# Causal attention and a routed MoE on one core: the padding, the words and the first stage reordered, the third batch's choice inside the last batch

## The chip, the cores and the metric

One Trainium2 chip, one of its cores. The metric is the time of one execution on the device in microseconds. The engines are named TensorE (PE in the profile), VectorE (DVE), ScalarE (ACT), GpSimd (POOL) and SyncE (SP).

## The reference

Input x is 4 batches of 512 rows of 256 values, all in float32. One layer of causal attention with one head and one layer of experts, each behind a layer norm and with its input added:

```python
x = x + attn(layernorm(x), Wq, Wk, Wv)        # softmax over the causal scores / 16
x = x + ffn(layernorm(x))
# ffn: shared = swiglu(x, wg_s, wu_s, wd_s) * 0.1           (inner width 256)
affinity = sigmoid(x @ centroids.T)                          # 16 experts
_, top_idx = top_k(affinity + gate_bias, 2)
weights = top_aff / (top_aff.sum(-1, keepdims=True) + 1e-9)
# routed = sum over the two chosen experts of weight * swiglu(x, wg[e], wu[e], wd[e])   (inner width 128)
```

## The kernel before

**Precision.** Every matrix product is made of three products on operands split into a high and a low part (`split3`, lines 277 to 281). A high part is a copy by ScalarE, a low part the difference, by VectorE (`sub`, line 759, for activations) or by GpSimd (`weights_lo`, line 444, for the weights). So each operand passes ScalarE and then VectorE or GpSimd before TensorE takes it.

**Stages.** Each engine has one hand-written program in order; semaphores tie them together. First come constants, the first norm and the product A of the transposed Wq and Wk. Then `batch` runs for the four batches of 512 rows: queries, values, four score tiles (`scores`), their softmax (`row_max`, `exps`), transposes of the probabilities (`probsT`), the attention sums (`attend`, `attended`). The experts of batch b - 1 are handled inside batch b: `rows_T` and `logits_T` make the affinities, `gates` their exp, `choose` (line 802) picks two experts of a row and leaves `hot_b`, TensorE's `rank` counts in it, `weigh` makes the weights, `take_ranks` and `place` the slot of each row in its expert's list. GpSimd's `name_rows` and `send_rows` scatter the rows into the lists in DRAM (`expert_rows`). The last batch and its experts follow behind the loop, beside the shared expert (`gate`, `up`, `shared_down`).

Then 47 tiles of 128 rows run through a pipeline (`pipelined`, line 267): SyncE loads a tile of a list (line 357), TensorE transposes it (line 1316), makes gate, up and down, ScalarE scales the result (line 711), and GpSimd scatters it to `expert_out` (line 508). Last, the two results of each row are added and stored.

**Around the change.**

- SyncE's queue (lines 304 to 351) is one list in order. `load_weights(n)` loads the parts of weight n (two shared halves, then 16 experts) into one of four raw buffers, two of which lie in the tile `rows`; a buffer is free when `w_lo_done` says that its last user is split. ScalarE makes the high parts at fixed places of its program (`weights_hi`): in batch 0 weight 7 right behind the normalized rows of the next batch (line 634) and ahead of `exps(3)`.
- The fill (line 346) writes one tile of padding rows at the head of each expert's list, from `padding`, a part of `rows`; it stands behind the load of weight 6. `filled` is waited for in `name_rows`, `copy_rows` and before the tile loads.
- `keep_x2T(b)` (line 331) stores the transposed rows of batches 0 and 1; `rows_T` of batch b waits for `kept` before it overwrites them (line 617).
- `rows_free` says that a batch's rows have been sent; `copy_rows` (line 555) waits for it, and GpSimd gives it in `free_rows`, behind `rsqrt`.
- GpSimd's first `rsqrt` (line 479) stands behind all constants; TensorE's first transposes (line 1077) wait for `consts`, the last of them. ScalarE copies the transposed Wq and Wk out of PSUM (line 660).
- In the last batch VectorE runs `choose(2)` behind `batch_stats`, with the shift of the new rows in its middle (`midway`).
- The table of tiles: TensorE's product of sums (line 1293) stands behind `shared_down(1)`; VectorE copies three parts of it out; TensorE reads twelve words into registers (`take_word`), then come `shared_down(2)` and six filler products (`stay_awake`, line 1097).

Of the kernel before, what the change touches and what calls it, by code (L numbers as in the profile page):

```python
# [5 lines left out]
P = 128  # L6
# [10 lines left out]
LN_EPS = 1e-5  # L17
# [9 lines left out]
def block_causal_attention_and_moe(  # L27
# [37 lines left out]
    with ctx:  # L65
# [11 lines left out]
        padding = rows[:, 0, BT - 1, :]  # L77
# [132 lines left out]
        consts = sem("consts"); table_consts_done = sem("table_consts_done")  # L210
# [94 lines left out]
        def _(sp):  # L305
# [37 lines left out]
            for n in range(3, 7):  # L343
                load_weights(n)
# [3 lines left out]
            for n in range(7, WEIGHTS):  # L348
                load_weights(n)
# [32 lines left out]
        def _(pool):  # L382
# [9 lines left out]
            def make_padding(rows_):  # L392
# [6 lines left out]
                                 pattern=[[-1, P]], channel_multiplier=1))  # L399
            step(g.memset(minus_half[:], -0.5))  # L400
# [9 lines left out]
            make_padding(padding)  # L410
            step(g.iota(lane_u[:], pattern=[[0, 1]], base=0, channel_multiplier=1))
# [24 lines left out]
            def rsqrt(nth, tiles, mean_var, plus_eps, rs, mv_ready, added, ready):  # L436

                n = tiles.stop - tiles.start
                pool.wait_ge(mv_ready, nth + 1)
                g.tensor_scalar(plus_eps[:, tiles], mean_var[:, tiles, 1], LN_EPS, None, ALU.add).then_inc(added, 1)  # L440
                pool.wait_ge(added, nth + 1)
                g.tensor_tensor(rs[:, tiles], plus_eps[:, tiles], minus_half[:, 0:n], ALU.pow).then_inc(ready, 1)

# [6 lines left out]
            def name_rows(b):  # L450

                pool.wait_ge(filled, 16)
# [23 lines left out]
            def input_rsqrt(b):  # L476
                rsqrt(b, slice(STAT_TILES[b].start, STAT_TILES[b].stop), mv1, veps1, rstd1, ln1_mv, ln1_ve, ln1_rstd)

            input_rsqrt(0)
# [9 lines left out]
            def batch(b, first, last):  # L489
                weights_lo(*LOWS[b])  # L490
                if b > 1:
                    name_rows(b - 2)
                    send_rows(b - 2)
                rsqrt(b, slice(0, BT), mv2, veps2, rstd2, ln2_mv, ln2_ve, ln2_rstd)
                if b > 1:
                    free_rows(b - 2)
# [16 lines left out]
        def _(act):  # L513
# [41 lines left out]
            def copy_rows(b, choices=range(2)):  # L555
                act.wait_ge(filled, 16)
# [19 lines left out]
            def batch(b, first, last):  # L576
# [65 lines left out]
                else:  # L642
                    act.wait_ge(kept, 16 * (B - 2))
                    for k in range(B - 2):
                        act.dma_start(back[k][:].rearrange("p h c s -> p (h c s)").bitcast(F32),
                                      x2T_kept[k]).then_inc(x2T_back[k], 16)
                probsT(3)
                if not first:
                    gates(b - 1)
# [10 lines left out]
            for n in range(2):  # L660
                act.wait_ge(wT_done, n + 1)
# [724 lines left out]
```

## Time and profile before

| | us |
|---|---|
| three runs | 248.02, 246.01, 247.91 |
| median | 247.91 |
| the profiled execution | 247.98 |
| its span, first to last instruction | 246.2 |
| mean granted TensorE clock | 0.938 |

The page of the profile gives the busy share of the span: TensorE 81%, VectorE 63%, ScalarE 59%, GpSimd 53%. Times in rows are from the span's start. A row of the timeline has start, duration, engine, line, operation, what it writes and reads, sizes, count, and in brackets the idle time of its engine before it with what ended it; a count above 1 joins neighbours into one row. A granted clock of 1.00 is 2.4 GHz, 0.50 is 1.2 GHz, and what lies between is a mean over a stretch that held both.

### The profile page before, as it was taken

To read this page: it belongs to the slowest core of one execution; us is meant where nothing else is said; L and a number is where in the kernel's file an instruction comes from. 1 tells how busy PE (TensorE), PEld (TensorE's weight loads), DVE (VectorE), ACT (ScalarE), POOL (GpSimd) and SP (SyncE) were. 2 spreads that over 40 slices of the span, in tenths; PEclk is the share of its full clock that TensorE was granted. 3 is DMA by queue.
4 is the path that set the end of the run, shared out by engine and by line. 5 is a ranking of instruction groups with operands and counts; after the bars stand their busy time and mean duration, and the time that the engine had idled before them with its cause. 6 is when DMAs were issued, how large, how long until landed. Compare 5 with 4: busy or idle time off the path is not lost.

```text
span 246.2 us, 4977 instructions
## 1 busy us (share of the span) xinstructions
PE 199.8 (81%) x1343; PEld 174.6 (71%) x1343; DVE 155.0 (63%) x585; ACT 145.5 (59%) x360; POOL 129.8 (53%) x156
## 2 busy tenths in 40 slices
PE   0697849987978999896989648999999999988700
PEld 0595737875767878684668546999999999976700
DVE  2187436273998599758499713766767666742875
ACT  2676835679577738565773201788888878873100
POOL 6469928226936722732377820176776767673000
PEclk9999986999999999999799977999999999999765
DMA  6986994403601700374032224466655554101996
GB/s 217 343 228 187 254 277 150 123 27 105 234 0 46 278 23 3 109 227 178 23 109 87 86 88 131 112 185 188 196 190 180 142 146 139 64 3 37 357 385 244
DMA packets 32042, 37.55 MB, mean 152 GB/s; under 512 B 3964, under 2 KB 28432, under 8 KB 31504
## 3 DMA queue, kind: packets, MB, share of 16 engines
q1 hardware_dynamic: 25760, 24.61, 34.5%
q0 software_dynamic: 3792, 8.43, 9.4%
q10 hardware_dynamic: 2464, 4.19, 5.0%
q8 instruction: 12, 0.20, 0.3%
q14 instruction: 14, 0.11, 0.1%
HBM read 22.49 MB, written 16.70 MB: 159 GB/s over the span
## 4 chain that ended last, share of the span: by engine, by line
PE 32%; DVE 17%; issue 14%; DMA 13%; POOL 12%; ACT 7%; SPq 3%; POOLq 0%; ACTq 0%; DVEq 0%
PE bank L279 9%; PE bank L280 8%; PE bank L281 8%; POOL expert_out L508 7%; DMA both<-expert_out 4%; DMA rows<-in_L_ffn_wd_dram 3%; POOL w_lo L447 3%; DMA expert_out<-y_sb,dest 3%; DMA w_raw<-in_L_ffn_wd_s_dram 3%; DVE pT L760 2%; PE bank L1100 2%; SPq L325 2%; PE bank L1316 2%; ACT w_hi L519 1%; DVE res L1063 1%
## 5 line engine op out<-in xcount | busy, mean ns | idle before, releaser
L508 POOL DMA_INDIRECT expert_out<-y_sb,dest x47 | 46.2, 984 | 35.0 <-issue 18.4
L760 DVE TENSOR_TENSOR gT_lo<-bank,gT_hi 128x256 fp32r<-128x256 f32 x47 | 19.9, 424 | 20.4 <-ACT gT_hi L697 20.2
L279 PE MATMUL bank<-w_hi,gT_lo 128*128 x94 | 30.3, 322 | 0.0
L468 POOL DMA_INDIRECT expert_rows<-rows,slot_u x24 | 24.1, 1002 | 11.7 <-issue 10.5
L281 PE MATMUL bank<-w_hi,gT_hi 128*128 x94 | 26.7, 284 | 0.0
L280 PE MATMUL bank<-w_lo,gT_hi 128*128 x94 | 26.5, 282 | 0.0
L697 ACT ACTIVATE gT_hi<-bank 128x256 fp32r<-128x256 f32 x47 | 17.5, 375 | 14.8 <-PE bank L1316 14.8
L711 ACT ACTIVATE y_sb<-bank,gate 128x256 f32<-128x256 f32 x47 | 22.3, 475 | 2.1 <-PE bank L281 0.7
L447 POOL TENSOR_TENSOR w_lo<-w_raw,w_hi 128x768 fp32r<-128x768 f32 x10 | 18.2, 1833 | 8.9 <-ACT w_hi L519 8.9
L447 POOL TENSOR_TENSOR w_lo<-rows,w_hi 128x768 fp32r<-128x768 f32 x8 | 14.6, 1837 | 11.8 <-ACT w_hi L519 11.8
L701 ACT ACTIVATE sg<-bank 128x128 f32<-128x128 f32 x47 | 13.0, 277 | 9.6 <-PE bank L281 9.6
L1316 PE MATMUL bank<-ident,ring 128*128 128x128 f32 x94 | 17.8, 273 | 0.8 <-DVE gT_lo L760 0.8
L279 PEld LDWEIGHTS bank<-w_hi,gT_lo 128*128 128x128 f32 x94 | 18.0, 191 | 0.2
L280 PEld LDWEIGHTS bank<-w_lo,gT_hi 128*128 128x128 f32 x94 | 18.0, 191 | 0.0
L760 DVE TENSOR_TENSOR pT<-bank,pT 128x512 fp32r<-128x512 f32 (+3 forms) x16 | 7.8, 488 | 15.9 <-ACT pT L613 15.9
L281 PEld LDWEIGHTS bank<-w_hi,gT_hi 128*128 128x128 f32 x94 | 17.6, 188 | 0.0
L279 PE MATMUL bank<-w_hi,hT_lo 128*128 x47 | 17.2, 365 | 0.4 <-DVE hT_lo L760 0.4
L279 PE MATMUL bank<-v_both,pT 128*128 128x256 f32 x40 | 13.2, 329 | 4.0 <-DVE pT L760 4.0
L1042 DVE TENSOR_TENSOR h<-sg,bank 128x128 f32<-128x128 f32 x47 | 13.2, 281 | 1.8 <-ACT sg L701 1.6
L760 DVE TENSOR_TENSOR hT_lo<-bank,hT_hi 128x128 fp32r<-128x128 f32 x47 | 13.4, 284 | 0.8 <-ACT hT_hi L705 0.7
L606 ACT ACTIVATE probs<-bank,nbias 128x512 f32<-128x512 f32 (+3 forms) x16 | 8.4, 524 | 9.0 <-DVE nbias L908 9.0
L1340 PE MATMUL bank<-ident,h 128*128 128x128 f32 x47 | 12.9, 275 | 0.8 <-DVE hT_lo L760 0.8
(224 smaller groups left out, 688.7 us busy)
## 6 DMA issues: line engine op xcount, KB each, us to landing
ring<-expert_rows SPq DMA_DIRECT2D x47, 129.0 KB, 2.7
both<-expert_out SPq DMA_DIRECT2D x8, 512.0 KB, 5.9
expert_rows<-rows SPq DMA_DIRECT2D x1, 2064.0 KB, 11.1
res<-in_L_attn_x_dram SPq DMA_DIRECT2D x4, 512.0 KB, 5.7
x2T_kept<-x2T SPq DMA_DIRECT2D x2, 1024.0 KB, 4.2
out_dram<-res ACTq DMA_DIRECT2D x8, 256.0 KB, 5.4
rows<-in_L_ffn_wg_dram SPq DMA_DIRECT2D x8, 128.0 KB, 2.6
rows<-in_L_ffn_wu_dram SPq DMA_DIRECT2D x8, 128.0 KB, 2.5
```

Source lines behind the costliest of these rows:

```text
L279: pe.matmul(acc, lo, rhi, start=first, stop=False)
L280: pe.matmul(acc, hi, rlo, start=False, stop=False)
L281: return pe.matmul(acc, hi, rhi, start=False, stop=last)
L447: g.tensor_tensor(w_lo[:, slot_of(n), :], raw[RAW[n]], w_hi[:, slot_of(n), :].bitcast(F32), ALU.subtract).then_inc(w_lo_done, 1)
L468: g.indirect_dma_start(expert_rows, bass.IndirectOffsetOnAxis(slot_u[:, b // (B - 1), c, t:t + 1], 0), rows_of[b][:, c, t, :], None).then_ ...
L508: g.indirect_dma_start(expert_out, bass.IndirectOffsetOnAxis(dest[:, k:k + 1], 0), y_sb[:, k, :], None, bounds_check=RESULTS - 1, oob_is_e ...
L697: a.activation(gT_hi[:, j % 4, :], bank[:, j % 2, 0:D], ACT.Copy).then_inc(a_t, 1)
L701: a.activation(sg[:, j % 2, :], bank[:, 2 + j % 2, 0:I], ACT.Silu).then_inc(a_silu, 1)
L711: a.activation(y_sb[:, k, :], bank[:, 6 + j % 2, 0:D], ACT.Copy, scale=gate[:, k:k + 1]).then_inc(a_y, 1)
L760: return v.tensor_tensor(dst, src, hi.bitcast(F32), ALU.subtract)
L1042: v.tensor_tensor(h[:, j % 2, :], sg[:, j % 2, :], bank[:, 2 + j % 2, I:2 * I], ALU.mult).then_inc(d_h, 1)
L1316: ins = pe.transpose(bank[:, j % 2, c * P:(c + 1) * P], ring[:, k, c * P:(c + 1) * P], ident[:])
```

## The change

Ten edits, none of which changes what is computed:

1. `padding` gets a tile of its own. The fill moves behind the last weight load, ahead of `keep_x2T`; the waits for `filled` in `name_rows` and `copy_rows` go, the one before the tile loads stays.
2. TensorE's first transposes wait for a new semaphore, `ident_done`, given behind the identity; the wait for all constants moves ahead of the values.
3. GpSimd's first `rsqrt` moves from behind all constants to right behind the padding.
4. The copies of the transposed Wq and Wk go from ScalarE to VectorE, behind its first shift.
5. `free_rows` moves ahead of `rsqrt` in batch 2.
6. In the last batch ScalarE's `gates(2)` stands ahead of `probsT(3)`, and VectorE's `choose(2)` ahead of its own `probsT(3)`; `weigh(2)` and then the shift follow `batch_stats`.
7. Behind the loop VectorE takes the third batch's ranks and places its rows before the x2T split and the shared products.
8. Eight filler products stand ahead of the third batch's rank product.
9. The product of sums stands ahead of `shared_down(1)`, and the words are the first part to be copied.
10. Three fillers, not six, stand ahead of the first tile, behind waits for the rest of the table.

The diff, cut to its core (definitions that only moved are left out):

```diff
-        padding = rows[:, 0, BT - 1, :]
+        padding = sb("padding", [P, ROW])[:]
...
             sp.wait_ge(cenT, 1)
-            for n in range(3, 7):
+            for n in range(3, WEIGHTS):
                 load_weights(n)
             sp.wait_ge(consts, 1)
             sp.dma_start(expert_rows.rearrange("(e l p) r -> l p e r", e=E, p=P)[0],
                          padding.unsqueeze(1).broadcast_to([P, E, ROW])).then_inc(filled, 16)
-            for n in range(7, WEIGHTS):
-                load_weights(n)
             keep_x2T(0)
             keep_x2T(1)
...
+            pool.sem_inc(ident_done, 1)
             step(g.memset(minus_half[:], -0.5))
...
             make_padding(padding)
...
+            input_rsqrt(0)
             step(g.iota(lane_u[:], pattern=[[0, 1]], base=0, channel_multiplier=1))
...
             def name_rows(b):
-                pool.wait_ge(filled, 16)
...
-            input_rsqrt(0)
             table_consts()
...
                     name_rows(b - 2)
                     send_rows(b - 2)
+                if b > 1 and not last:
+                    free_rows(b - 2)
                 rsqrt(b, slice(0, BT), mv2, veps2, rstd2, ln2_mv, ln2_ve, ln2_rstd)
-                if b > 1:
+                if last:
                     free_rows(b - 2)
...
             def copy_rows(b, choices=range(2)):
-                act.wait_ge(filled, 16)
...
+                if last:
+                    gates(b - 1)
                 probsT(3)
-                if not first:
+                if not first and not last:
                     gates(b - 1)
...
-            for n in range(2):
-                act.wait_ge(wT_done, n + 1)
-                a.activation(wqkT[:, n].rearrange("p c n -> p (c n)"), bank[:, n, :], ACT.Copy).then_inc(wT_copied, 1)
             transposed(0, pe_xT, a_xT, xT_hi, 6, None, 0)
...
             input_shift(0)
+            for n in range(2):
+                dve.wait_ge(wT_done, n + 1)
+                v.tensor_copy(wqkT[:, n].rearrange("p c n -> p (c n)"), bank[:, n, :]).then_inc(wT_copied, 1)
             dve.wait_ge(wv_done, 1)
...
                     transposed(b + 1, a_xT, d_xT, xT_lo, xT_hi, 6, pe_s, BT * (b + 1), [0])
+                else:
+                    choose(b - 1)
                 probsT(3)
...
                 batch_stats(b)
-                if not first:
-                    choose(b - 1, (lambda: row_shift(b)) if last else None)
+                if not first and not last:
+                    choose(b - 1)
+                if last:
+                    weigh(b - 1)
+                    row_shift(b)
 
             over_batches(batch)
-            weigh(B - 2)
-            shared_hidden(0, 0)
-            transposed(B - 1, a_x2T, d_x2T, x2T_lo, x2T_hi, 6, None, 0)
             take_ranks(B - 2, 3)
             place(B - 2)
+            transposed(B - 1, a_x2T, d_x2T, x2T_lo, x2T_hi, 6, None, 0)
+            shared_hidden(0, 0)
             shared_hidden(0, 1)
...
             sums = bank[:, 4, 0:2 * EXPERT_TILES + WORDS]
+            v.tensor_copy(word[:], sums[0:1, 2 * EXPERT_TILES:]).then_inc(words_done, 1)
             v.tensor_copy(tile_at[:], sums[0:1, 0:EXPERT_TILES]).then_inc(tiles_done, 1)
...
             pe.wait_ge(ld_wqk, 32)
-            pe.wait_ge(consts, 1)
+            pe.wait_ge(ident_done, 1)
...
             ins.then_inc(a_done, 1)
+            pe.wait_ge(consts, 1)
             pe.wait_ge(wv_done, 2)
...
             pe.wait_ge(d_o, BT * B)
+            stay_awake(2, 8)
             rank(last - 1, bank[:, 3])
...
-            pe.wait_ge(ranks_read, 2 * B)
-            shared_down(1)
             pe.wait_ge(table_consts_done, 1)
             pe.wait_ge(spread_done, 3)
             pe.wait_ge(a_gs, HALVES * 2 + 1)
             pe.matmul(bank[:, 4, 0:2 * EXPERT_TILES + WORDS], ones_e[:, 0:1].broadcast_to([P, P]), spread[:],
                       start=True, stop=True).then_inc(table_sums, 1)
+            pe.wait_ge(ranks_read, 2 * B)
+            shared_down(1)
...
             shared_down(2)
-            stay_awake(4, 6)
+            pe.wait_ge(repeats_done, 1)
+            pe.wait_ge(tiles_done, 1)
+            stay_awake(4, 3)
```

On SyncE's queue, where the loads of the expert weights stand (the loads of `rows` and `w_raw` are the raw buffers), before:

```order
L326 DMA rows<-in_L_ffn_wd_dram 128x256
L346 DMA expert_rows<-rows 128x16x258
L325 DMA rows<-in_L_ffn_wg_dram 128x2x128
L325 DMA rows<-in_L_ffn_wu_dram 128x2x128
L326 DMA rows<-in_L_ffn_wd_dram 128x256
```

and now, at the end of the weight loads:

```order
L325 DMA w_raw<-in_L_ffn_wg_dram 128x2x128
L325 DMA w_raw<-in_L_ffn_wu_dram 128x2x128
L326 DMA w_raw<-in_L_ffn_wd_dram 128x256
L346 DMA expert_rows<-padding 128x16x258
L333 DMA x2T_kept<-x2T 128x2048 x2
```

The fill stood between weights 6 and 7; now it stands between weight 17 and the stores of x2T.

On VectorE in the last batch, from the affinities (`logit`) on, before (pT is a split of probabilities, stats and mv the norm, en to hot_b the choice, shift the new rows'):

```order
L875 TENSOR_SCALAR logit<-bank 128x64
L760 TENSOR_TENSOR pT<-bank,pT 128x128
...
L750 BN_AGGR mv<-stats 128x2 x4
L808 TENSOR_SCALAR en<-en 128x64
L809 RECIPROCAL aff<-en 128x64
L810 TENSOR_TENSOR biased<-aff,bias_all 128x64
L812 MAX top<-biased 128x8 x4
L756 SCALAR_TENSOR_TENSOR shift<-mv,rstd 128x4
L817 MAX_INDEX top_at<-top,biased 128x8 x4
...
L822 TENSOR_TENSOR hot_b<-hot 128x64
```

and now:

```order
L876 TENSOR_SCALAR logit<-bank 128x64
L809 TENSOR_SCALAR en<-en 128x64
...
L823 TENSOR_TENSOR hot_b<-hot 128x64
L758 TENSOR_TENSOR pT<-bank,pT 128x128
...
L748 BN_AGGR mv<-stats 128x2 x4
...
L841 TENSOR_TENSOR weight<-taff,tsum 128x8
L754 SCALAR_TENSOR_TENSOR shift<-mv,rstd 128x4
```

The whole choice moved ahead of the last split of probabilities; between the aggregate and the shift stand now the five instructions that make the weights.

On TensorE behind the loop, the end of the shared expert's products (xT, hs_odd and pT hold its operands) and the table, before:

```order
L281 MATMUL bank<-xT,w_hi 128x512
L279 MATMUL bank<-w_hi,hs_odd 128x256
...
L281 MATMUL bank<-w_hi,hs_odd 128x256
L1293 MATMUL bank<-spread,ones_e 128x108
L1299 TENSOR_LOAD word x12
```

and now:

```order
L281 MATMUL bank<-xT,w_hi 128x512
L1298 MATMUL bank<-spread,ones_e 128x108
L279 MATMUL bank<-w_hi,hs_odd 128x256
...
L281 MATMUL bank<-w_hi,hs_odd 128x256
L1306 TENSOR_LOAD word x12
```

The product of sums moved ahead of the 24 products of `shared_down(1)`; the reads of the words stay behind them.

## Rows read from the trace of the kernel before

**Rows 1.** The chain that ended last: start us, us, what.

```profile
26.61 7.93 DMA rows<-in_L_ffn_wd_dram
...
158.46 0.68 POOL expert_out L508
...
222.16 0.98 POOL expert_out L508
```

**Rows 2.** Timeline of ScalarE in batch 0.

```profile
30.15 1.08 ACT L533 ACTIVATE xn<-res,shift,rstd 128x256 f32<-128x256 f32 x2
...
34.56 0.84 ACT L519 ACTIVATE w_hi<-rows 128x768 fp32r<-128x768 f32 x1 [3.32 <-DMA rows<-in_L_ffn_wd_dram]
...
37.01 0.84 ACT L519 ACTIVATE w_hi<-w_raw 128x768 fp32r<-128x768 f32 x1 [0.98 <-DMA w_raw<-in_L_ffn_wd_dram]
```

**Rows 3.** Timeline of SyncE's queue: start and length of an issue.

```profile
22.41 0.43 SPq L346 DMA_DIRECT2D expert_rows<-rows  x1
...
24.11 1.13 SPq L325 DMA_DIRECT2D rows<-in_L_ffn_wg_dram  x1
...
62.74 0.43 SPq L333 DMA_DIRECT2D x2T_kept<-x2T  x1
```

**Rows 4.** DMA issues: tiles, queue, count, KB each, median us to landing.

```profile
expert_rows<-rows SPq DMA_DIRECT2D x1, 2064.0 KB, 11.1
...
x2T_kept<-x2T SPq DMA_DIRECT2D x2, 1024.0 KB, 4.2
...
rows<-in_L_ffn_wd_dram SPq DMA_DIRECT2D x8, 128.0 KB, 3.1
```

**Rows 5.** Stretches: busy us of each engine, granted clock, DMA share, GB/s.

```profile
38.20:42.00 3.80, 3.80 (x15) 2.30 (x14) 3.46 (x10) 2.26 (x5) 3.80 (x3) 0.53 0.60 177
...
115.90:118.50 2.60, 2.57 (x12) 2.23 (x13) 2.10 (x5) 2.60 (x4) 0.58 (x3) 0.69 0.00 0
...
118.50:120.25 1.75, 1.75 (x6) 0.76 (x5) 1.65 (x7) 1.72 (x4) 0.00 (x0) 0.50 0.00 0
```

**Rows 6.** Timeline of VectorE and TensorE where batch 1 starts.

```profile
40.16 0.68 DVE L760 TENSOR_TENSOR xT<-bank,xT 128x512 fp32r<-128x512 f32 x1
...
41.96 0.58 PE L279 MATMUL bank<-xT,a_lo 128*128 128x512 f32 x1
```

**Rows 7.** Timeline of VectorE and GpSimd in the first stage.

```profile
5.69 0.38 DVE L737 BATCH_NORM_AGGREGATE mv<-picked 128x2 f32<-128x6 f32 x4
...
6.63 0.23 POOL L440 TENSOR_SCALAR veps<-mv 128x4 f32<-128x4 f32 x1
```

**Rows 8.** Timeline of ScalarE and VectorE in batch 2.

```profile
77.04 0.59 ACT L526 ACTIVATE x2T<-bank 128x512 fp32r<-128x512 f32 x1
...
90.66 2.01 ACT L564 ACTIVATE rows<-x 128x1024 f32<-128x1024 f32 x2 [3.58 <-POOLq L473]
...
92.78 0.22 DVE L822 TENSOR_TENSOR hot_b<-hot 128x64 bf16<-128x64 f32 x1
```

**Rows 9.** Timeline of VectorE in the last batch.

```profile
107.13 0.29 DVE L760 TENSOR_TENSOR pT<-bank,pT 128x128 fp32r<-128x128 f32 x1 [0.16 <-ACT pT L613]
...
111.98 0.16 DVE L808 TENSOR_SCALAR en<-en 128x64 f32<-128x64 f32 x1
...
114.94 0.23 DVE L822 TENSOR_TENSOR hot_b<-hot 128x64 bf16<-128x64 f32 x1
```

**Rows 10.** Timeline of TensorE and VectorE around the table of tiles.

```profile
136.16 0.28 PE L279 MATMUL bank<-w_hi,hs_odd 128*128 128x256 f32 x1
...
139.00 0.37 PE L1293 MATMUL bank<-spread,ones_e 128*128 128x108 f32 x2
...
139.71 0.15 DVE L1025 CAST word<-bank 1x12 uint32<-1x12 f32 x1
...
145.01 0.55 PE L279 MATMUL bank<-w_hi,pT 128*128 128x256 f32 x1 [5.64 <-issue]
...
150.27 1.84 PE L1100 MATMUL bank<-before_b,ones_b 128*128 128x512 bf16 x6
```

More of the change, by code:

```diff
@@ L209, in block_causal_attention_and_moe @@
         c_step = sem("c_step")
-        consts = sem("consts"); table_consts_done = sem("table_consts_done")
+        consts = sem("consts"); ident_done = sem("ident_done"); table_consts_done = sem("table_consts_done")
         w_hi_done = sem("w_hi_done"); w_lo_done = sem("w_lo_done")
@@ L410, in _, with rsqrt, input_rsqrt @@
             make_padding(padding)
+            def rsqrt(nth, tiles, mean_var, plus_eps, rs, mv_ready, added, ready):
+                n = tiles.stop - tiles.start
+                pool.wait_ge(mv_ready, nth + 1)
+                g.tensor_scalar(plus_eps[:, tiles], mean_var[:, tiles, 1], LN_EPS, None, ALU.add).then_inc(added, 1)
+                pool.wait_ge(added, nth + 1)
+                g.tensor_tensor(rs[:, tiles], plus_eps[:, tiles], minus_half[:, 0:n], ALU.pow).then_inc(ready, 1)
+            def input_rsqrt(b):
+                rsqrt(b, slice(STAT_TILES[b].start, STAT_TILES[b].stop), mv1, veps1, rstd1, ln1_mv, ln1_ve, ln1_rstd)
+            input_rsqrt(0)
             step(g.iota(lane_u[:], pattern=[[0, 1]], base=0, channel_multiplier=1))
@@ L434, in table_consts @@
                 ins.then_inc(table_consts_done, 1)
[L436 to L442, printed above, removed]
             def weights_lo(*nth):
@@ L475, in _ @@
             pool.sem_inc(rows_free, 1)
-            def input_rsqrt(b):
-                rsqrt(b, slice(STAT_TILES[b].start, STAT_TILES[b].stop), mv1, veps1, rstd1, ln1_mv, ln1_ve, ln1_rstd)
-            input_rsqrt(0)
             table_consts()
@@ L1024, in _ @@
                             ALU.is_gt, ALU.mult).then_inc(repeats_done, 1)
-            v.tensor_copy(word[:], sums[0:1, 2 * EXPERT_TILES:]).then_inc(words_done, 1)
             for half in range(HALVES):
```

## The prediction

> **What bounds the kernel now.** I read the chain of waits first, then the timeline of ScalarE where that chain enters a DMA, then SyncE's queue and the DMA issues, and last the clock table. The reader is to see three things.
>
> First, the end is set by the stage of the 47 expert tiles. GpSimd's first scatter of results stands in the chain at 158.46 us and its last at 222.16 [rows 1], (222.16 - 158.46) / 46 = 1.38 us a tile, and nothing in that stage or behind it is touched. So whatever brings the first tile forward brings the end forward by as much, and every term below is counted as a shift of that tile.
>
> Second, the chain runs through one transfer far ahead of it: the load of a weight's down part, 7.93 us from 26.61 [rows 1]. ScalarE runs in order. After the normalized rows at 30.15 it stands for 3.32 us until that load has landed, splits the weight at 34.56, and three instructions later stands again for 0.98 us before the next weight [rows 2]. Behind these two splits wait the exps, the transposes of batch 0 and the start of batch 1. SyncE shows why the load is late: at 22.41 it issued the padding's fill of the expert lists, and the weight's load only at 24.11, behind it on the same queue [rows 3]. The fill is 2064 KB and takes 11.1 us from issue to landing, until 33.5; a down part takes 3.1 us in the median [rows 4].
>
> Third, TensorE pays for that stand twice. Between 38.2 and 42.0 the granted clock was 0.53, so mostly the lower level of 1.2 GHz, and it had stood idle before [rows 5]. Batch 1's operand was complete at 40.16 + 0.68 = 40.84, but its first product starts at 41.96, because TensorE was still in its filler products at the low clock [rows 6]: 1.12 us.
>
> **The change part by part.**
>
> *Fill behind the weight loads.* The load that ScalarE waits for is issued when GpSimd frees its buffer, at 24.11, and GpSimd's work up to there does not change. With the usual 3.1 us for its last part it lands near 28.5, before ScalarE comes to it at 31.2. So both stands go: -3.32 - 0.98 = -4.3 us. Bounds: -4.3, and -3.3 if the second weight is late by itself. What is late next is TensorE's own work, which has no wait of this size until batch 1.
>
> *TensorE's clock there.* Without the stand the gap between its products shrinks to parts of a microsecond, I expect the clock to stay at 2.4 GHz, and the 1.12 us go: -1.1, bounds 0 (the clock falls all the same) and -1.1.
>
> *The first stage.* GpSimd's first rsqrt starts at 6.63, after all constants, though its input is complete at 5.69 + 0.38 = 6.07 [rows 7]. Now it stands right behind the padding and can start when the input comes: -0.5 us on the chain rsqrt, shift, normalized rows, transposes. Bounds -0.5 and 0. The remaining constants end some 3.6 us later, near 10.2, still before TensorE's new wait for them ahead of the values, near 15. The two copies of the transposed projections go from ScalarE to VectorE, which is idle there. Their product waits for other operands in any case; I cost them at nothing, and 0.5 if ScalarE's place was the better one. The earlier release of the identity I cost at nothing too: the transposes that it frees are through before the normalized rows come, which TensorE needs next.
>
> *What the fill now stands ahead of.* SyncE's next transfer is the store of x2T, issued at 62.74 right behind the last weight load [rows 3]. ScalarE may not overwrite x2T before that store has landed, which it wants to do at 77.04 [rows 8]. With everything 5.9 us earlier the fill is issued near 56.8 and x2T is wanted at 71.1. At the 11.1 us that the fill took with loads beside it, and 4.2 us for the store [rows 4] behind it, the store lands at 56.8 + 11.1 + 4.2 = 72.1: 1.0 us late. Alone the fill should be quicker. Bounds 0 and +1.0; I take +0.3.
>
> The Trainium skill, "DMA: Bandwidth & Descriptors", section "Queues, rings and completion order", says that each DMA engine consumes one queue's descriptors in ring order; the late weight load behind the fill [rows 1, 4] agrees. By that rule the store takes its turn after the fill, and the sum carries up to +1.0; if the two moved side by side it would carry 0.
>
> *Earlier freeing of the rows buffer in batch 2.* ScalarE's copy at 90.66 waited 3.58 us for GpSimd, which frees the buffer only behind its rsqrt. But VectorE is choosing experts until 92.78 + 0.22 = 93.00 and TensorE waits for that choice [rows 8]. What is late next is at the same place: -0.1, bounds -0.2 and 0.
>
> *The third batch's choice inside the last batch.* Before, the choice starts at 111.98 and ends at 114.94 + 0.23 = 115.17, some 2.9 us of work [rows 9]. Now it stands ahead of the last split of probabilities, which started at 107.13, so that this split ends near 110.5. TensorE comes to the product that wants it only behind a gate product of the shared expert and waits little. VectorE's own queue loses more: behind the split stand three statistics, two attention sums and the aggregate, which were through when the choice began at 111.98; from 110.4 they take some 2.9 us back to back and end near 113.3, 1.3 us later, and with them the shift, ScalarE's normalized rows, the x2T transposes and their split. Against it, TensorE ran this stretch at the low clock after a stand in front of the rank product: 0.69 on the mean of 2.6 us, which is 0.62 of them at 1.2 GHz, and 0.50 in the next 1.75 us [rows 5], 1.6 + 1.75 = 3.4 us together. Eight filler products now fill most of that stand. If the clock holds, half of the 3.4 us would go; as the transposes in them are not all bound by the clock I take 1.4, but the products also start 1.3 us later, so what is left at the last choice is about nothing: I take +0.2. Bounds -0.5 (the slots, placed earlier, help more) and +1.6 (the clock falls and the 1.3 us stay). GpSimd's sends of the third batch start some 2 us earlier, but TensorE, not they, decides when the first tile is transposed.
>
> *Table sums ahead of the shared product.* From the sums' product at 139.00 to the words' copy, 139.71 + 0.15 = 139.86, TensorE has nothing to do; then it reads twelve words into registers, and its next product comes at 145.01 [rows 10]. Those 0.86 us now lie beside the shared product, which took from 136.16 to 139.00; the sums' own 0.37 us stay on TensorE: -0.5. Bounds -0.4, and -2.8 if the register loads run beside the whole shared product. The loads themselves stay.
>
> *Three fillers fewer.* Six of them take 1.84 us from 150.27 [rows 10], 0.31 each: -0.9. Bounds -0.6 and -1.3: 512 columns at 2.4 and at 1.2 GHz, three times.
>
> **Sum.** -4.3 - 1.1 - 0.5 + 0.3 - 0.1 + 0.2 - 0.5 - 0.9 = -6.9 us. The profiled execution took 247.98 us (span 246.2 and 1.8 around it), which is 0.07 above the median of the three runs, 247.91. 247.98 - 6.9 = 241.1 us. All best ends together give -10.7 (237.3), all worst, the 0.5 for the projections' copies with them, -1.2 (246.8).
>
> **The rivals.**
>
> *Store behind the fill.* The stand moves to batch 2: ScalarE waits there for x2T. For it: the same order hurt the weight load. Against: the queue is otherwise empty then. If the fill and the store took a quarter longer than the rows say (15.3 x 1.25 = 19.1), the store would land at 75.9, 4.8 us after it is wanted: 241.1 - 0.3 + 4.8 = 245.6. A single microsecond is inside the forecast.
>
> *Slower than before.* The same wait decides the sign: from a stand of 7.2 us on (6.9 and the 0.3 that is in the sum), so with the store landing after 78.3, the kernel is slower than before. What could do it are GpSimd's scatters of batch 0, which fall into the same microseconds on the same DMA engines: if they stretch fill and store by six tenths (15.3 x 1.6 = 24.5), the store lands at 81.3, 10.2 us late, and the time is 241.1 - 0.3 + 10.2 = 251.0. Against it: the fill took its 11.1 us with weight loads beside it already, and the store its 4.2 us.
>
> *The clock falls in the last batch anyway.* VectorE's choice delays the rows by 1.3 us and the fillers end before the rows come. Before, the low clock followed a stand in front of the rank; now a shorter one is left, in front of the transposes. Price +1.4 on top, what the products of this stretch gave back at full clock: 242.5.
>
> *The fill was not the cause.* If the weight load is late for other reasons, such as the many loads of the time, only the small terms stay, -0.5 - 0.1 + 0.2 - 0.5 - 0.9 = -1.8: 246.2. Against it: the load is 5 us over its median exactly while the fill is in flight.
>
> **How the numbers follow.** The forecast gets 0.65, the clock rival 0.15, the store late by several microseconds 0.11, the fill as no cause 0.06, slower 0.03. The likeliest case alone reaches from 239.3 to 242.8; to hold 8 in 10 the range takes in the clock rival and the smaller stands: 239.2 to 244.6. About 1% (2.5 us) is what a measurement of this kernel can tell from no change, as three runs spread over 2.0 us. Faster by more than that means under 245.4: forecast, clock rival and all but the largest stands, 0.91. Within 1%: the fill as no cause and large stands, 0.06. Slower: 0.03.
>
> **What would show it.** Right: ScalarE's two waits for weight loads are gone in batch 0, batch 1's first product starts near 36.0 with the clock at 1.00 around it, the fill is issued near 57, the scatters of the third batch start near 112, and the first tile's transpose stands near 145. Wrong: a wait of over 1 us for the stored x2T on ScalarE in batch 2; a clock of 0.5 behind the eight fillers; the tile stage at another pace than 1.38 us.

## The result and the profile after

The changed kernel takes 238.31 us (median; 237.04 to 238.82) where the kernel before took 247.90 beside it: ratio 0.961, 95% interval 0.954 to 0.969. One more execution, of 391.49 us, was disturbed and is left out. The forecast was 241.1 us with a range from 239.2 to 244.6, so the direction was right and the gain too small. In a repeat of the changed kernel beside the kernel before (ninth run below) the gain was 8.0 us, 246.28 against 238.26: still more than the 6.9 of the forecast. The profiled execution took 238.82 us (span 237.1), 9.16 less than the 247.98 of the one before; the terms below are counted in these two. A stand is a time in which TensorE is idle.

The page of the changed kernel, with its TensorE busy share and the granted clock in 40 slices:

```profile
span 237.1 us, 4982 instructions
...
PE 196.3 (83%) x1348; PEld 171.5 (72%) x1348; DVE 156.2 (66%) x587; ACT 144.7 (61%) x358; POOL 129.6 (55%) x156
...
PEclk9999999999999999999999979999999999999765
```

By this row the low clock is left in one place ahead of the tiles, the slice around 139 us (for the first microseconds the row can't be trusted, see the end). The chain of waits (start us, us, what) no longer holds the weight load of [rows 1], and the tile stage is the same, only earlier:

```profile
149.26 0.68 POOL expert_out L508
...
163.32 4.81 DMA expert_out<-y_sb,dest
...
214.09 2.11 DMA expert_out<-y_sb,dest
```

The first scatter moved from 158.46 to 149.26 (-9.20). A scatter's transfer has its start: the eleventh scatter is at 163.32, the last at 214.09. The pace is (214.09 - 149.26) / 46 = 1.41 us a tile, and 1.41 in the kernel before too, whose last scatter is at 223.45. The 1.38 of the prediction took the last but one, 222.16, for the last; no term of its sum hangs on that. The timeline of the changed kernel where [rows 2, 3, 6, 8] stood (start us, us, engine, line, operation, idle time before it in brackets):

```profile
31.23 0.83 ACT L519 ACTIVATE w_hi<-rows 128x768 fp32r<-128x768 f32 x1
...
32.57 0.84 ACT L519 ACTIVATE w_hi<-w_raw 128x768 fp32r<-128x768 f32 x1
...
36.12 0.68 DVE L758 TENSOR_TENSOR xT<-bank,xT 128x512 fp32r<-128x512 f32 x1
...
36.86 0.50 PE L279 MATMUL bank<-xT,a_lo 128*128 128x512 f32 x1
...
57.53 0.43 SPq L346 DMA_DIRECT2D expert_rows<-padding  x1
...
71.83 0.59 ACT L526 ACTIVATE x2T<-bank 128x512 fp32r<-128x512 f32 x1
```

ScalarE's splits of the two weights stand without an idle time in brackets. Batch 1's first product follows its operand (36.12 + 0.68) by 0.06 us instead of 1.12 and starts 5.10 us earlier. The fill is issued at 57.53, and x2T is overwritten at 71.83 without a wait. The table of tiles, where [rows 10] stood:

```profile
130.63 0.37 PE L1298 MATMUL bank<-spread,ones_e 128*128 128x108 f32 x2
130.77 0.37 PE L279 MATMUL bank<-w_hi,hs_odd 128*128 128x256 f32 x1
...
132.36 0.15 DVE L1027 CAST word<-bank 1x12 uint32<-1x12 f32 x1
...
133.56 0.28 PE L281 MATMUL bank<-w_hi,hs_odd 128*128 128x256 f32 x1
137.63 0.37 PE L279 MATMUL bank<-w_hi,pT 128*128 128x256 f32 x1 [3.79 <-issue]
...
142.07 0.82 PE L1106 MATMUL bank<-before_b,ones_b 128*128 128x512 bf16 x3
142.73 0.60 PE L1325 MATMUL bank<-ident,ring 128*128 128x128 f32 x4
```

This is the stretch in which the two kernels differ by more than I forecast. From the words to the next product it is 137.63 - 132.51 = 5.12 us; before it was 145.01 - 139.86 = 5.15 [rows 10]. But before, TensorE had no product left when the words came, and now the second shared product runs until 133.84, 1.3 us into the reads. The first tile's transpose of the kernel before, on the same view, completes the account:

```profile
151.95 0.60 PE L1316 MATMUL bank<-ident,ring 128*128 128x128 f32 x4
```

| where | before | after | shift there | forecast |
|---|---|---|---|---|
| batch 1's first product | 41.96 | 36.86 | -5.10 | -4.3 - 1.1 - 0.5 = -5.9 |
| end of the gate and up products ahead of the table | 136.16 | 130.63 | -0.43 | +0.3 - 0.1 + 0.2 = +0.4 |
| product behind the register reads | 145.01 | 137.63 | -1.85 | -0.5 |
| third shared product, until the fillers | 5.26 long | 4.44 long | -0.82 | none |
| fillers, until the first tile's transpose | 1.68 long | 0.66 long | -1.02 | -0.9 |
| sum at the first tile | 151.95 | 142.73 | -9.22 | -6.9 |

The last column has the terms at the place where each shows. Two rows make up the miss: -1.35 in the reads and -0.82 in a product that I had not priced.

### The profile page after: what moved, and what is told of

It is laid out like the page before. It is cut to its first block, busy times and chain, and to the rows that moved or that the text cites. A ratio compares the mean times of both kernels' runs of the same rounds, so it can differ in the third digit from the quotient of the medians.

```text
span 237.1 us, 4982 instructions
## 1 busy us (share of the span) xinstructions
PE 196.3 (83%) x1348; PEld 171.5 (72%) x1348; DVE 156.2 (66%) x587; ACT 144.7 (61%) x358; POOL 129.6 (55%) x156
## 4 chain that ended last, share of the span: by engine, by line
PE 37%; DVE 27%; issue 11%; ACT 10%; DMA 9%; POOL 4%; ACTq 0%; POOLq 0%; DVEq 0%; SPq 0%
PE bank L279 10%; PE bank L280 9%; PE bank L281 9%; DMA both<-expert_out 4%; POOL expert_out L508 3%; PE bank L1325 3%; DMA expert_out<-y_sb,dest 3%; DVE pT L758 3%; ACT xn L533 2%; PE bank L1349 2%; ACT w_hi L519 2%; DMA res<-in_L_attn_x_dram 1%; DVE res L1068 1%; DVE res L1066 1%; DVE stats L931 1%
## 5 line engine op out<-in xcount | busy, mean ns | idle before, releaser
L470 POOL DMA_INDIRECT expert_rows<-rows,slot_u x24 | 23.6, 983 | 11.8 <-issue 7.4
L279 PE MATMUL bank<-v_both,pT 128*128 128x256 f32 x40 | 12.6, 314 | 4.3 <-DVE pT L758 4.1
```

The lines of the kernel that those rows point to most:

```text
L279: pe.matmul(acc, lo, rhi, start=first, stop=False)
L470: g.indirect_dma_start(expert_rows, bass.IndirectOffsetOnAxis(slot_u[:, b // (B - 1), c, t:t + 1], 0), rows_of[b][:, c, t, :], None).then_ ...
```

## The experiments

Theory A: the reads run while products of the shared expert are still being executed, so what decides is when the words come; and the shorter stand behind it brings TensorE's clock back sooner. Rival B is my sum: the reads start when the shared product is through. Beside these, the other terms were taken one by one. Medians here are set beside those of the kernel before, run next to them: 246.70 for the first four runs, 247.27 for the next four, 246.28 for the last four.

**The fill alone, and the fill put back.** The first, on the kernel before:

```diff
-        padding = rows[:, 0, BT - 1, :]
+        padding = sb("padding", [P, ROW])[:]
...
-            for n in range(3, 7):
+            for n in range(3, WEIGHTS):
                 load_weights(n)
...
-            for n in range(7, WEIGHTS):
-                load_weights(n)
```

with the two waits for `filled` gone. Expected:

> The kernel before with one part of the change: padding in a tile of its own, the fill issued behind all weight loads, the two waits for the fill on GpSimd and ScalarE gone. Theory (the fill alone made the weight load late, and the late load let TensorE's clock fall): ScalarE's two waits in batch 0 (3.32 and 0.98 us) are gone, batch 1's first product starts at 36.9 instead of 41.96, the first scatter of the tile stage stands at 153.3 instead of 158.46, and the time is 247.9 - 5.2 = 242.7 us. Rival (the waits were only part of it, and the reordered first stage carried the rest): ScalarE's waits are gone but the first product of batch 1 starts behind 37.5, and the time is 243.5 to 245. Rival (the fill at its new place takes the gain back in batch 2 when nothing else is changed): a wait for the stored x2T on ScalarE there, and a time above 244.

The second gives the changed kernel `range(3, 7)` ahead of the fill and the rest behind it. Expected:

> The changed kernel with the fill put back between the seventh and the eighth weight load, all else as changed. Theory: ScalarE waits for the same weight's load again, 3 to 4 us and then about 1 us, TensorE's clock in the stretch behind it falls to near 0.5, and the time is 238.3 + 5.2 = 243.5 us. Rival (with the first stage reordered the load has more room): less than +3 us, under 241.3.

Measured: 242.47 us (ratio 0.986, 0.981 to 0.991) and 243.46 us (0.988, 0.984 to 0.993). The timeline of the kernel before with the fill alone moved:

```profile
31.37 0.84 ACT L516 ACTIVATE w_hi<-rows 128x768 fp32r<-128x768 f32 x1
...
36.60 0.50 PE L279 MATMUL bank<-xT,a_lo 128*128 128x512 f32 x1
...
71.57 0.59 ACT L523 ACTIVATE x2T<-bank 128x512 fp32r<-128x512 f32 x1
```

and of the changed kernel with the fill put back:

```profile
35.84 0.84 ACT L521 ACTIVATE w_hi<-rows 128x768 fp32r<-128x768 f32 x1 [5.22 <-DMA rows<-in_L_ffn_wd_dram]
...
42.14 0.59 PE L279 MATMUL bank<-xT,a_lo 128*128 128x512 f32 x1
```

The granted clock (third from the end) at the start of batch 1, first with the fill alone, then with the fill put back:

```profile
36.00:38.00 2.00, 2.00 (x9) 1.28 (x8) 1.90 (x6) 0.22 (x1) 2.00 (x2) 1.00 0.73 192
```

```profile
38.00:40.00 2.00, 2.00 (x10) 2.00 (x11) 1.32 (x4) 1.43 (x4) 2.00 (x2) 0.50 0.13 40
```

Batch 1's first product moves by 41.96 - 36.60 = 5.36 us with the fill alone, and back by 42.14 - 36.86 = 5.28 us when the fill is put back, where one wait of 5.22 us stands for the two of before. Each is a difference of two single executions; with the code of the changed kernel up to here this product starts between 36.26 and 37.72 us over the runs, so a few tenths of it are chance. By the medians the fill alone gives 246.70 - 242.47 = 4.2 us; the profiled execution of the kernel before, 247.98, lies above that median. The fill is the whole of the gain up to batch 1, and the rivals about it fall: nothing waits in batch 2.

**The table's order alone, and the reads held back.** On the kernel before, the sums' product goes ahead of `shared_down(1)` and the copy of the words ahead of the other two copies. Expected:

> The kernel before with one part of the change: the sums' product ahead of the second shared product and the words copied first. Theory A (TensorE's twelve register reads start as soon as the words are there, while products of the shared expert still run): from the sums' product at 136.2 the words are copied 1.9 us later, near 138.0, and the next product starts 5.1 us behind that, at 143.1 to 143.2 instead of 145.01; the shared product behind it takes 4.4 to 5.3 us; the time is 247.9 - 1.85 - 0 to 0.8 = 245.2 to 246.1 us. Theory B (my sum: the reads begin when the shared product is through, and only the 0.5 us between sums and words are hidden): next product at 144.5, time 247.4 us.

On the changed kernel one wait is added:

```diff
             pe.wait_ge(words_done, 1)
+            pe.wait_ge(pe_down, 4)
             for n in range(WORDS):
                 take_word(n)
```

Expected:

> The changed kernel with one wait more on TensorE: the register reads of the words wait until the second shared product is through. Theory A (in the changed kernel the reads run beside the last third of that product): they begin at 133.8 instead of 132.5, the next product starts at 138.9 to 139.0 instead of 137.63, and the shared product behind it takes 4.4 to 5.3 us; the time is 238.3 + 1.3 + 0 to 0.8 = 239.6 to 240.4 us. Theory B (the reads begin only when the array has nothing queued, so the wait adds nothing): next product within 0.2 us of 137.63, time 238.3 us.

Measured: 243.39 us (ratio 0.985, 0.979 to 0.991) and 239.91 us (0.973, 0.969 to 0.978). The timeline of the kernel before with the table's order alone:

```profile
136.51 0.37 PE L1291 MATMUL bank<-spread,ones_e 128*128 128x108 f32 x2
...
137.96 0.15 DVE L1022 CAST word<-bank 1x12 uint32<-1x12 f32 x1
...
139.43 0.28 PE L281 MATMUL bank<-w_hi,hs_odd 128*128 128x256 f32 x1
143.22 0.35 PE L279 MATMUL bank<-w_hi,pT 128*128 128x256 f32 x1 [3.51 <-issue]
...
147.63 1.51 PE L1100 MATMUL bank<-before_b,ones_b 128*128 128x512 bf16 x6
```

and of the changed kernel with the reads held:

```profile
132.55 0.15 DVE L1027 CAST word<-bank 1x12 uint32<-1x12 f32 x1
...
133.72 0.28 PE L281 MATMUL bank<-w_hi,hs_odd 128*128 128x256 f32 x1
139.25 0.55 PE L279 MATMUL bank<-w_hi,pT 128*128 128x256 f32 x1 [5.25 <-issue]
...
144.52 1.05 PE L1106 MATMUL bank<-before_b,ones_b 128*128 128x512 bf16 x3
```

With the order alone, the next product comes 143.22 - 136.51 = 6.71 us behind the gate and up products instead of 145.01 - 136.16 = 8.85: -2.14, with 5.11 us from the words to it. Held back, the reads begin when the shared product ends, at 134.00, and the next product comes 5.25 us later; measured from the words it is 6.55 us instead of 5.12, so +1.43. Theory A had +1.3, B nothing: B falls. The product behind them lasts 4.41 us after the stand of 3.51 us and 5.27 after the stand of 5.25. The twelve runs and the two kernels fall into three groups: 2.95 us after the stand of 0.33 (two reads, below), 4.1 to 4.4 after stands of 2.95 to 3.93 us, 5.26 to 5.27 after stands of 5.25 to 5.65. Inside the middle group the length doesn't follow the stand (4.44 after 2.95, 4.14 after 3.48). In the kernel before the granted clock in this product was at the lower level to its end (stretches as in [rows 5], granted clock third from the end):

```profile
145.00:148.00 3.00, 2.99 (x14) 3.00 (x15) 0.05 (x1) 0.00 (x0) 0.00 (x0) 0.50 0.36 91
148.00:150.20 2.20, 2.20 (x12) 2.17 (x11) 0.64 (x1) 0.00 (x0) 0.00 (x0) 0.50 0.81 212
```

and in the changed kernel:

```profile
137.60:140.00 2.40, 2.37 (x12) 2.40 (x13) 0.00 (x0) 0.00 (x0) 0.00 (x0) 0.55 0.32 82
140.00:142.10 2.10, 2.10 (x15) 2.06 (x15) 0.69 (x1) 0.00 (x0) 0.00 (x0) 0.70 0.88 223
```

There it begins near 1.2 GHz and ends at 2.4: the rise falls into the product, not behind it. In the two runs with the earliest words (below) it is the fall that does so: the products start 0.12 us apart up to the eighth or the eleventh, and behind it 0.21 us apart, to the end.

**The last batch.** The changed kernel without the eight fillers, and the changed kernel with the choice and VectorE's order behind the loop put back (edits 6 and 7), also without them. Expected:

> The changed kernel without the eight filler products behind the last batch's attention. Theory (the fillers hold the clock over the stand ahead of the transposes): TensorE's granted clock falls below 0.8 between 112 and 118 us as it did in the kernel before, the last batch's rank, transposes and logits come about 1.4 us later, the sums' product at 132.0 instead of 130.63; time 239.7 us. Rival (the stand is short enough by itself, or the transposes bind, not the clock): sums' product within 0.4 us of 130.63, time 238.3 us.

> The changed kernel with the third batch's choice put back behind the last batch's statistics, and without the eight fillers: the last batch as in the kernel before, the rest as changed. Theory from the traces (the choice and the fillers together gave about 0.2 us): from the first product of batch 1 to the second shared product 94.2 us as in the kernel before instead of 93.9, time 238.5 us. Rival (the choice with its fillers carries a good part of what the forecast missed, by an earlier send of the third batch): time above 239.5 us.

Measured: 239.99 us (ratio 0.966, 0.960 to 0.973) and 238.33 us (0.966, 0.961 to 0.971): as times the two can't be told from the changed kernel, as traces they can. Stretches of the changed kernel without the eight fillers, to be set against 1.00 in both of them with the fillers:

```profile
112.00:114.00 2.00, 1.78 (x9) 1.78 (x10) 0.00 (x0) 1.67 (x3) 0.07 (x1) 0.50 0.00 0
114.00:116.00 2.00, 2.00 (x8) 1.48 (x8) 1.84 (x3) 1.81 (x4) 1.70 (x2) 0.75 0.18 66
```

From batch 1's first product to the sums' product it is 130.63 - 36.86 = 93.77 us in the changed kernel, 132.14 - 37.42 = 94.72 without the fillers (+0.95, expected +1.4), and 131.51 - 37.72 = 93.79 with the choice put back. In the other runs that have both edits this stretch takes 93.82 to 93.92 us, so the 0.95 is no chance. So moving the choice costs 0.95 us, the fillers give it back, and up to the sums the pair is worth nothing. The price of the clock rival was 0.95 and not 1.4.

**Words still earlier, and fewer reads.** If A holds, the words' copy can go ahead of the two shared products that stand in front of it on VectorE:

```diff
-            for half in range(HALVES):
-                shared_hidden(2, half)
             dve.wait_ge(table_sums, 1)
...
             v.tensor_copy(word[:], sums[0:1, 2 * EXPERT_TILES:]).then_inc(words_done, 1)
+            for half in range(HALVES):
+                shared_hidden(2, half)
...
-            stay_awake(4, 3)
```

> The changed kernel with the words copied on VectorE ahead of the two shared products that stood in front of the copy, and without the three fillers ahead of the first tile. Theory A (the reads begin with the words, however much is queued on the array): words at 131.3 instead of 132.36, next product at 136.5 to 136.7 instead of 137.63 (-1.05), and the first tile is transposed when its load lands, between 140.3 and 141 instead of at 142.73; time 238.3 - 1.9 = 236.4 us. Theory B (the sequencer gets to the reads only when few products are left in the array's queue): next product at 137.3 or later, time above 237.2 us.

In the next run only two words are read there, the other ten one a tile behind a tile's first products, and fourteen fillers stand ahead of the first tile:

> The changed kernel with the words copied early, only two of the twelve words read ahead of the third shared product and one more in each of the next ten tiles, and fourteen fillers ahead of the first tile instead of three. Theory A (ten reads of 0.43 us are what the stand consists of, and the tile stage hides one read a tile): no stand over 0.6 us between the second and the third shared product, the third starts at 134.0 to 134.4, the clock stays at 1.00, the first tile is transposed at its landing, 140.3 to 141; pace of the tile stage 1.38 us as before; time 236.4 us. Rival (a read in the tile stage stalls TensorE there): the first ten tiles take 0.2 to 0.43 us longer each, and 2 to 4 us are lost again: 238.5 to 240.5 us.

Measured: 237.23 us (ratio 0.959, 0.955 to 0.962) and 237.92 us (0.962, 0.958 to 0.966). The timelines, first with the words early:

```profile
131.74 0.15 DVE L1025 CAST word<-bank 1x12 uint32<-1x12 f32 x1
...
134.10 0.28 PE L281 MATMUL bank<-w_hi,hs_odd 128*128 128x256 f32 x1
137.34 0.36 PE L279 MATMUL bank<-w_hi,pT 128*128 128x256 f32 x1 [2.96 <-issue]
...
141.55 0.87 PE L1324 MATMUL bank<-ident,ring 128*128 128x128 f32 x4
```

and with two words read:

```profile
134.80 0.35 PE L279 MATMUL bank<-w_hi,pT 128*128 128x256 f32 x1 [0.33 <-DVE pT L758]
...
141.66 0.90 PE L1325 MATMUL bank<-ident,ring 128*128 128x128 f32 x4 [0.71 <-DMA ring<-expert_rows]
```

Early words bring the next product to 6.16 us behind the sums (131.18) instead of 7.00, -0.84 of the expected 1.05: it is now 5.45 us from the words to it, 0.33 more than with later words, and again so in the last run. So theory A holds only in part here: something kept the reads 0.33 us from words that were there, as that run's theory B has it. B's own marks, 137.3 and 237.2 us, were met by a hair (137.34, 237.23), but this execution was already 0.55 us late at the sums; they decide nothing. The operand of the third product is not what it waited for: in the run with two reads it was there at 134.80. With two reads the stand is gone (0.33 us, for that operand): the stand consisted of the reads. But then the first tile waits for its own load, and the first tiles are slower. The scatters of that run, first, eleventh and last:

```profile
148.36 1.00 POOL L508 DMA_INDIRECT expert_out<-y_sb,dest  x1 [11.61 <-ACT y_sb L709]
...
163.66 0.98 POOL L508 DMA_INDIRECT expert_out<-y_sb,dest  x1 [0.43 <-issue]
...
214.03 0.98 POOL L508 DMA_INDIRECT expert_out<-y_sb,dest  x1 [0.30 <-issue]
```

The first ten steps take (163.66 - 148.36) / 10 = 1.53 us each instead of (163.32 - 149.26) / 10 = 1.41 in the changed kernel, 1.2 us together; behind them the pace is that of the other runs. So the reads are not free there: the rival about the tile stage holds in its place and direction, with 0.12 us a read where it had 0.2 to 0.43.

**The first stage.** The changed kernel once more; then with the first stage as before; then with seven more transposes on TensorE where it stands idle; and last the early words with the first stage as before:

> The changed kernel once more, beside the next three on one chip. Both theories: 238.3 us, the values' first product of batch 0 between 15.2 and 15.6 us, batch 1's first product between 36.9 and 37.7, the second shared product's words 1.7 us behind the sums' product.

> The changed kernel with the first stage as before: GpSimd's first rsqrt behind all constants, the projections' copies on ScalarE, TensorE's first wait for all constants. Theory from the traces so far (the earlier transposes are lost again in the eight slow or fast products behind them, so the reorder gave nothing): transposes of the first rows at 10.35 instead of 10.05, values at 15.1 to 15.4, batch 1's first product 36.6 to 36.9; time 238.0 us, within 0.5 us of the changed kernel. The forecast's term: 0.5 us later at batch 1, 238.8 us.

> The changed kernel with seven more transposes of a weight block (their results are not read) on TensorE between the projections' transposes and those of the first rows, where it stands for 1.8 us. Theory (the eight products at 12.3 run at 0.63 to 0.80 us each until TensorE's clock rises, and it rises late because of that stand): most of the eight take 0.38 us, they end 0.8 to 1.3 us earlier, the values start at 13.9 to 14.5 instead of 15.2 to 15.6; what of it arrives at batch 1 depends on the weights' loads: 0 to 1.0 us, time 237.3 to 238.3 us. Rival (their pace is set by something else, as the loads' traffic): values at 15.2 to 15.6, time 238.3 us.

> The changed kernel with the words copied early and no fillers ahead of the first tile (as in the seventh run), and the first stage as before. Theory: the sum of the two, 238.3 - 1.1 - 0.3 = 236.9 us; next product behind the register reads 6.2 us after the sums' product instead of 7.0. Rival (the parts don't add up, the first tile waits for its load): first tile's transpose idle on its load, 237.5 us or more.

Measured: 238.26 (ratio 0.967, 0.962 to 0.972), 238.40 (0.968, 0.963 to 0.972), 238.01 (0.964, 0.959 to 0.968) and 236.28 us (0.960, 0.955 to 0.964). The eight products of the first stage, of one size each, as the view of their line shows them (shortest, median and longest ns, first and last start), in the changed kernel:

```profile
L1097 PE MATMUL bank<-x x8: 379/634/796, 12.3 to 15.2; 128*128 128x256 f32 x8
```

and with the seven transposes more:

```profile
L1099 PE MATMUL bank<-x x8: 379/379/483, 12.0 to 13.6; 128*128 128x256 f32 x8
```

With TensorE kept busy ahead of them they are short and the values start at 13.61 us instead of 15.23, a gain of 1.6 us as the theory had it. Little of it arrives: batch 1's first product stands at 36.42, against 36.86 there and 36.26 in the repeat of the changed kernel, where the values started at 14.63 (both earlier than that run's expectation). ScalarE shows why in the timeline of the run with the transposes:

```profile
14.23 0.85 ACT L519 ACTIVATE w_hi<-w_raw 128x768 fp32r<-128x768 f32 x1 [1.74 <-DMA w_raw<-in_L_ffn_wd_s_dram]
...
16.26 0.58 ACT L664 ACTIVATE a_hi<-bank 128x512 fp32r<-128x512 f32 x1
```

The split of the product, for which the queries wait, is queued behind two splits of weights whose loads have not landed. Once the product is that early, an earlier one only makes that wait longer. In the profiled execution of the changed kernel it was not so: there the queries' first product follows the values without a stand.

The runs show a second loss, which I had not expected. The changed kernel, from its first exps (`probs`) on to VectorE's split of batch 1's operand:

```profile
25.11 0.69 ACT L605 ACTIVATE probs<-bank,nbias 128x512 f32<-128x512 f32 x1 [1.80 <-DVE nbias L909]
...
34.40 0.69 DVE L758 TENSOR_TENSOR xT<-bank,xT 128x512 fp32r<-128x512 f32 x1 [0.68 <-ACT xT L526]
```

and with the first stage as before:

```profile
25.33 0.69 ACT L605 ACTIVATE probs<-bank,nbias 128x512 f32<-128x512 f32 x1 [1.81 <-DVE nbias L909]
...
34.22 0.69 DVE L761 TENSOR_TENSOR xT<-bank,xT 128x512 fp32r<-128x512 f32 x1 [0.27 <-ACT xT L526]
...
36.68 0.50 PE L279 MATMUL bank<-xT,a_lo 128*128 128x512 f32 x1
```

From the exps to batch 1's first product it is 36.86 - 25.11 = 11.75 us with the new first stage, and 36.68 - 25.33 = 11.35 with the old one. Of the runs with the fill moved, all with the new first stage have 11.72 to 11.76, and the three with the old one 11.32 to 11.35. VectorE stands 0.68 us ahead of that split in the former and 0.27 in the latter; why is open. So the new first stage loses 0.4 us there, about as much as its earlier transposes could have gained.

The early words with the first stage as before gave the lowest median, 236.28 us. Its interval overlaps that of the changed kernel, so that it beats the changed kernel is made likely by the trace (first tile's transpose at 140.84 against 142.01 in the repeat) and not proven by the times.

## Why the prediction was wrong, and where it was right

*Fill behind the weight loads* and *TensorE's clock there* were right: -5.4 forecast, and -5.36 and -5.28 measured by doing them alone and by undoing them. What the fill now stands ahead of (+0.3) cost nothing: x2T is overwritten without a wait. With it the rivals of a late store, the slower one among them, fell, and so did the one in which the fill was no cause.

*The first stage* (-0.5) gave nothing. The transposes did come 0.28 us earlier (10.07 against 10.35), but in the profiled executions the eight products behind them took longer, and the values started at 15.23 instead of 15.14. Values that do start earlier meet ScalarE's queue behind the weight loads, and behind the exps 0.4 us are lost again. I had followed the chain only up to the transposes.

*The third batch's choice* (+0.2) cost nothing, as two parts that cancel, 0.95 each, and the clock stayed at 1.00. Between batch 1 and the table 0.43 us were gained where I had a loss of 0.4, by the earlier freeing or elsewhere; no run separates them, and the kernel before with the fill alone shows about half of that gain.

*Table sums ahead of the shared product* is the step that failed. It said that the 0.86 us between sums and words now lie beside the shared product and that "the loads themselves stay", -0.5. The loads did stay, 5.1 to 5.25 us wherever twelve are read, but for the 0.33 us more with the earliest words. But they start with the words, while products ahead of them in the program are still being executed, so the gain is how much earlier the words come: 1.85 us in the changed kernel, 2.14 with this edit alone. I had this case as the far bound, -2.8, and took the near one, because in the rows of before the reads started on an idle TensorE in any case [rows 10]; those rows could not tell the two apart. I should have given the far bound a case of its own with a chance.

To this belongs a rule of the Trainium skill that I had not weighed: "Perfetto Trace Analysis", section "Sequencer Loop", says that a sequencer pushes engine instructions into a queue and starts control instructions itself. The held reads (+1.43) agree with it. By that rule alone the forecast's term would have been the whole lead of the words.

*The product behind the reads*, -0.82, had no term. I had taken its 5.26 us as fixed, though a stand of 5.64 us stood ahead of it and I had written down elsewhere that a stand lowers the clock. A shorter stand ahead of a product changed the length of the product too.

*Three fillers fewer* was right in size: -1.02 against -0.9. Some of it may be the clock's: six fillers, 1.68 us long in the kernel before, took 1.31 in the run with the fill alone.

So two sizes were missing, 1.35 and 0.82 us. The rest cancels, by luck, in the table at the top: 0.8 us less than forecast up to batch 1 (0.5 of it the first stage), 0.83 more between there and the table, 0.12 more at the fillers. The range ended at 239.2 because I let only my own values vary around the sum and gave the far bound of the reads no share.

## What to carry to other kernels

Look at what register reads wait for before moving them: here they followed their data, not the end of the products ahead of them, up to some 2 us before that end; so the copy that feeds them is what to bring forward. When a stand on TensorE shrinks, price the products behind it again at the clock that the shorter stand leaves. And before counting an earlier operand as a gain, follow its consumer's queue on the other engine to the next transfer that it stands behind.

## What the runs showed of the hardware

Twelve register reads on TensorE took 5.09 to 5.25 us from the words, or from the wait that held them, to the next product, 0.43 us each on the mean, whether the array was busy or idle. In the two runs with the earliest words they took 0.33 us more: there the words were copied 2.5 us before the last product ended (131.89 and 134.38), so the reads began some 2.2 us before that end and not earlier, if they lasted 5.12 as elsewhere; 2.2 us are 18 products of 0.12 us and their 18 weight loads. The Trainium skill, "TensorE: Matmul & The Clock Gate", section "Architectural detail: the array is 16× 32×32, not 1× 128×128", gives TensorE's queue as 64 instructions deep; 36 is below that, and no run here shows what else held the reads.

In the first stage the granted clock is listed as 1.00 in every run, yet the same eight products take from 379 to 796 ns each, in proportions that differ between executions of one kernel: the values started at 15.23 us in the profiled execution of the changed kernel and at 14.63 in its repeat. The two ends are 2.1 to 1, near the ratio of the clock's two levels, and with TensorE kept busy ahead of them most take 379: so there the column can't be trusted, and the durations decide.
